# Attention layers of a small transformer: the first half's queries are made ahead of the keys, the key sums move to ScalarE's accumulator, and copies move between VectorE and ScalarE

## The diff under test

In each layer the query product is split by halves into two PSUM banks; the first half's is issued ahead of the keys, and VectorE shifts it ahead of the keys' maximum. ScalarE takes the first half's query exponent ahead of the keys' exponents, sums the keys' exponents with `accum_out` (the four TensorE products for the key sums go, a VectorE addition comes), copies the second half's `Ekr` and both `Qf`. TensorE turns the first half's queries ahead of `mix`, and turns the second half's behind the first half's product with `Mm`; the second half's product stands behind the four small products of the feed-forward bias. In the norm ahead of the attention of layers 1 to 3 the first half is normed ahead of the second half's subtraction of the mean. `heads`, `wide`, `tile` are views; `step` counts an instruction and `step.settle()` waits for all so counted.

```diff
@@ -345,9 +345,10 @@
             return PS[:, (4, 7)[j], 0:P]
 
         ff_b1_ps = PS[:, 5, 0:HC]
-        k_ps, q_ps, v_ps, ctx_ps = (
-            PS[:, 2, 0:W], PS[:, 3, 0:W], PS[:, 4, 0:W], PS[:, 1, 0:P])
-        mix_ps, ksum_ps = PS[:, 2, 0:P], PS[:, 6, HC:HC + 1]
+        k_ps, v_ps, ctx_ps, mix_ps = PS[:, 2, 0:W], PS[:, 4, 0:W], PS[:, 1, 0:P], PS[:, 2, 0:P]
+
+        def q_ps(j):
+            return PS[:, (3, 6)[j], 0:P]
 
         def ekr_ps(j):
             return PS[:, (5, 7)[j], 0:P]
@@ -614,21 +615,31 @@
             experts(0)
             keep(LN_L1, back_ps, h_kept)
             act.wait_ge(l1_in, L1_DMAS * 16)
+
+            def query_exponent(l, j):
+
+                act.wait_ge(qe_ready, NJ * l + j + 1)
+                ac.activation(tile(Qe, j), tile(Qe, j), ACT.Exp, scale=QK_SCALE).then_inc(qexp_ready[j], 1)
+
             for l in range(LAYERS):
                 turned_out(ln_first(l))
+                query_exponent(l, 0)
                 act.wait_ge(kshift_ready, l + 1)
                 for j in range(NJ):
-                    ac.activation(tile(Ek, j), tile(k_ps, j), ACT.Exp, bias=kshift[:, 0:1]).then_inc(ek_ready[j], 1)
+                    ac.activation(tile(Ek, j), tile(k_ps, j), ACT.Exp, bias=kshift[:, 0:1],
+                                  accum_out=ksum[:, j:j + 1]).then_inc(ek_ready[j], 1)
                 act.wait_ge(v_made, l + 1)
                 ac.copy(Vt[:, :], v_ps).then_inc(v_read, 1)
-                act.wait_ge(qe_ready, l + 1)
-                for j in range(NJ):
-                    ac.activation(tile(Qe, j), tile(Qe, j), ACT.Exp, scale=QK_SCALE).then_inc(qexp_ready[j], 1)
+                act.wait_ge(ekr_made[1], l + 1)
+                ac.copy(tile(Ekr, 1), ekr_ps(1)).then_inc(ekr_ready[1], 1)
+                query_exponent(l, 1)
+                act.wait_ge(qt_made[0], l + 1)
+                ac.copy(tile(Qf, 0), qt_ps(0)).then_inc(qt_read[0], 1)
                 act.wait_ge(mix_made, l + 1)
                 act.wait_ge(kinv_ready, l + 1)
                 ac.activation(Mm[:, :], mix_ps, ACT.Copy, scale=kinv[:, 0:1]).then_inc(mm_ready, 1)
-                act.wait_ge(qt_made[0], l + 1)
-                ac.copy(tile(Qf, 0), qt_ps(0)).then_inc(qt_read[0], 1)
+                act.wait_ge(qt_made[1], l + 1)
+                ac.copy(tile(Qf, 1), qt_ps(1)).then_inc(qt_read[1], 1)
                 ac.preload_act_table(ACT.Gelu)
                 turned_out(ln_second(l))
                 act.wait_ge(ff_b1_ready, l + 1)
@@ -708,7 +719,7 @@
             step(ve.tensor_tensor(turn[:, 1:2], turn[:, 3:4], turn[:, 6:7], ALU.mult))
             step(ve.tensor_scalar(turn[:, 2:3], turn[:, 6:7], ROUND, None, ALU.mult))
 
-            def measure(n, srcs, guard, made, count, before=None, between=None):
+            def measure(n, srcs, guard, made, count, between=None, ahead=None):
 
 
                 k = measured(n) + 1
@@ -718,7 +729,7 @@
                     ve.bn_stats(mom[:, NS * j:NS * (j + 1), :].rearrange("p s k -> p (s k)"),
                                 srcs[j].rearrange("p (s d) -> p d s", s=NS)).then_inc(moments[j], 1)
 
-                def centre(j):
+                def centre(j, ahead=None):
                     c = slice(NS * j, NS * (j + 1))
                     dve.wait_ge(moments[j], k)
                     m2 = mom[:, c, 2]
@@ -730,14 +741,14 @@
                             ve.tensor_scalar(var[:, 1, c], m2, EPS * EPS / (1 + EPS) * D, None, ALU.add).then_inc(
                                 guarded2[j], 1)
                         ve.tensor_scalar(var[:, 0, c], m2, EPS * D, None, ALU.add).then_inc(guarded[j], 1)
+                    if ahead:
+                        ahead()
                     ve.tensor_tensor(cols(tile(Cen, j)), cols(srcs[j]), wide(mom[:, c, 1], NS),
                                      ALU.subtract).then_inc(centred[j], 1)
 
                 for j in range(NJ):
-                    if before:
-                        before(j)
                     spread_of(j)
-                    centre(j)
+                    centre(j, ahead if j else None)
                     if between and j < NJ - 1:
                         between(j)
 
@@ -958,27 +969,26 @@
             for l in range(LAYERS):
                 if l:
                     n = ln_first(l)
-                    measure(n, [fdown_ps(j) for j in range(NJ)], EPS, fdown_made, l, between=residual(fdown_ps, l, 0))
-                    norm(n, 0, Xn, normed[0])
+                    measure(n, [fdown_ps(j) for j in range(NJ)], EPS, fdown_made, l, between=residual(fdown_ps, l, 0),
+                            ahead=lambda: norm(n, 0, Xn, normed[0]))
                     residual(fdown_ps, l, 0)(1)
                     norm(n, 1, Xn, normed[1])
                     turned_out(n)
 
-                dve.wait_ge(k_made, l + 1)
-                ve.tensor_reduce(kshift[:, :], k_ps, AX_X, ALU.max, negate=True).then_inc(kshift_ready, 1)
-
-                dve.wait_ge(q_made, l + 1)
-                ve.tensor_reduce(qs[:, 0, :], heads(q_ps), AX_X, ALU.max).then_inc(qmax_ready, 1)
-                dve.wait_ge(qmax_ready, l + 1)
-                ve.tensor_tensor(heads(Qe[:, :]), heads(q_ps), wide(qs[:, 0, :], NH, DH), ALU.subtract).then_inc(
-                    qe_ready, 1)
-
-                for j in range(NJ):
-                    dve.wait_ge(ekr_made[j], l + 1)
-                    ve.tensor_copy(tile(Ekr, j), ekr_ps(j)).then_inc(ekr_ready[j], 1)
-
                 def head_part(k, j):
                     return qs[:, k, j * HEADS:(j + 1) * HEADS]
+
+                def head_shifted(j):
+
+                    dve.wait_ge(q_made, NJ * l + j + 1)
+                    step(ve.tensor_reduce(head_part(0, j), heads(q_ps(j)), AX_X, ALU.max))
+                    step.settle()
+                    ve.tensor_tensor(heads(tile(Qe, j)), heads(q_ps(j)), wide(head_part(0, j), HEADS, DH),
+                                     ALU.subtract).then_inc(qe_ready, 1)
+
+                def head_sum(j):
+                    dve.wait_ge(qexp_ready[j], l + 1)
+                    ve.tensor_reduce(head_part(1, j), heads(tile(Qe, j)), AX_X, ALU.add).then_inc(qsum_ready[j], 1)
 
                 def head_inverse(j):
                     dve.wait_ge(qsum_ready[j], l + 1)
@@ -989,19 +999,24 @@
                     ve.tensor_tensor(heads(tile(Qn, j)), heads(tile(Qe, j)), wide(head_part(2, j), HEADS, DH),
                                      ALU.mult).then_inc(qn_ready, 1)
 
-                for j in range(NJ):
-                    dve.wait_ge(qexp_ready[j], l + 1)
-                    ve.tensor_reduce(head_part(1, j), heads(tile(Qe, j)), AX_X, ALU.add).then_inc(qsum_ready[j], 1)
+                head_shifted(0)
+                dve.wait_ge(k_made, l + 1)
+                ve.tensor_reduce(kshift[:, :], k_ps, AX_X, ALU.max, negate=True).then_inc(kshift_ready, 1)
+                head_shifted(1)
+                head_sum(0)
                 head_inverse(0)
+                dve.wait_ge(ekr_made[0], l + 1)
+                ve.tensor_copy(tile(Ekr, 0), ekr_ps(0)).then_inc(ekr_ready[0], 1)
+                head_scaled(0)
+                dve.wait_ge(ek_ready[1], l + 1)
+                step(ve.tensor_tensor(kinv[:, :], ksum[:, 0:1], ksum[:, 1:2], ALU.add))
+                step.settle()
+                ve.reciprocal(kinv[:, :], kinv[:, :]).then_inc(kinv_ready, 1)
                 dve.wait_ge(ctx_made, l + 1)
                 ve.tensor_tensor(Cm[:, :], ctx_ps, headmask[:, :], ALU.mult).then_inc(cm_ready, 1)
-                head_scaled(0)
-                dve.wait_ge(ksum_made, l + 1)
-                ve.reciprocal(kinv[:, :], ksum_ps).then_inc(kinv_ready, 1)
+                head_sum(1)
                 head_inverse(1)
                 head_scaled(1)
-                dve.wait_ge(qt_made[1], l + 1)
-                ve.tensor_copy(tile(Qf, 1), qt_ps(1)).then_inc(qt_read[1], 1)
                 n = ln_second(l)
                 measure(n, [att_ps(j) for j in range(NJ)], EPS, att_made, l + 1)
                 dve.wait_ge(ff_b1_made, l + 1)
@@ -1290,7 +1305,10 @@
                     keep_warm(WARM_LAYERS, PS[:, 3, :])
 
                 te.matmul(k_ps, bd1[:, l, 1, :], both(ln1_b[:, l, :]), start=True, stop=False)
-                te.matmul(q_ps, ln1_b[:, l, :], both(bd1[:, l, 0, :]), start=True, stop=False)
+                for j in range(NJ):
+                    if l:
+                        pe.wait_ge(xb_ready, 2 * NJ * l)
+                    te.matmul(q_ps(j), ln1_b[:, l, :], bd1[:, l, 0, :], start=True, stop=False)
                 if l == 0:
                     for j in range(NJ):
                         pe.wait_ge(h_kept[j], 1)
@@ -1303,17 +1321,17 @@
                     return te.matmul(k_ps[:, j * P:(j + 1) * P], bd1_g[:, l, 1, :], tile(XT, j), start=False,
                                      stop=j > 0)
 
-                def rows_of(dst, w, j):
```

(43 more changed lines are left out.)

## The computation

```python
def _linear_attn(x, Wq, Wk, Wv, Wo, bo):
    split = lambda t: t.reshape(b, n, HEADS, DH).transpose(0, 2, 1, 3)   # 8 heads of 8
    scale = DH ** (-0.25)
    q = jax.nn.softmax(split(x @ Wq) * scale, axis=-1)    # over the 8 features of a head
    k = jax.nn.softmax(split(x @ Wk) * scale, axis=-2)    # over the 256 tokens
    v = split(x @ Wv)
    context = jnp.einsum('bhnd,bhne->bhde', k, v)
    out = jnp.einsum('bhnd,bhde->bhne', q, context)
    out = out.transpose(0, 2, 1, 3).reshape(b, n, dm)
    return out @ Wo + bo

def _forward(x, ...):
    for i in range(4):
        h = _layernorm(x, ln1_g[i], ln1_b[i])
        x = x + _linear_attn(h, Wq[i], Wk[i], Wv[i], Wo[i], bo[i])
        h = _layernorm(x, ln2_g[i], ln2_b[i])
        x = x + (jax.nn.gelu(h @ W1[i] + b1[i], approximate=False) @ W2[i] + b2[i])
    return x
```

## The kernel as it stood

| what | before |
|---|---|
| median of 3 runs (lowest to highest) | 132.6 us (131.78 to 132.73) |
| the profiled execution: its own time, its span on the slowest core | 131.46 us, 129.6 us |
| busy share PE, DVE, ACT, POOL | 92%, 65%, 56%, 27% |
| one layer, from one first reading of `att` to the next (71.14 to 84.75 and 84.75 to 98.36 in the chain) | 13.61 us |
| share of the chain that ended last: PE, DVE, issue, ACT | 68%, 18%, 5%, 3% |

### Profiler output for the unedited kernel

One profiled execution on the slowest core, in us unless ns is written; L12 is line 12 of the kernel. 1 busy time (PEld: TensorE's weight loads), 2 busy tenths in 40 slices (PEclk: granted clock), 3 DMA queues, 4 the chain that ended last, 5 costly groups with the idle time before them and its releaser, 6 DMA issues.

```text
span 129.6 us, 2282 instructions; the slowest of 8 cores (128.5 to 129.6 us)
## 1 busy us (share of the span) xinstructions
PE 118.9 (92%) x744; PEld 83.6 (64%) x744; DVE 84.8 (65%) x351; ACT 73.1 (56%) x155; POOL 34.7 (27%) x62
## 2 busy tenths in 40 slices
PE   5799999999999999997999899889997999999992
PEld 1472857558657756775777686668676857657751
DVE  3875496787961466878657866876697586351461
ACT  5303499668999932753635281548145525959610
POOL 6975500472029306403300422040304040000000
PEclk9999999999999999999999999999999999999999
DMA  2989998800000000000000000000000000000001
GB/s 65 187 223 287 301 311 293 329 25 0 0 3 0 5 0 0 3 0 5 0 0 0 0 0 0 5 0 0 3 0 5 0 0 0 0 0 3 5 0 40
DMA packets 2254, 6.80 MB, mean 52 GB/s; under 512 B 673, under 2 KB 1089, under 8 KB 1730
## 3 DMA queue, kind: packets, MB, share of 16 engines
q1 hardware_dynamic: 2208, 6.65, 17.3%
q0 software_dynamic: 32, 0.00, 0.0%
q10 hardware_dynamic: 2, 0.00, 0.0%
HBM read 6.52 MB, written 0.13 MB: 51 GB/s over the span
## 4 chain that ended last, share of the span: by engine, by line
PE 68%; DVE 18%; issue 5%; DMA 3%; ACT 3%; POOL 1%; ACTq 0%; DVEq 0%; POOLq 0%
PE PS L1197 12%; PE PS L1209 9%; PE PS L1374 4%; PE PS L1078 4%; DVE mom L718 4%; PE PS L1367 3%; DMA pp_i<-in_itok 3%; PE PS L1115 3%; PE PS L1032 3%; PE PS L1051 2%; PE PS L1307 2%; PE PS L1330 2%; DVE var L732 2%; DVE Xn L753 2%; DVE Cen L733 2%
## 5 line engine op out<-in xcount | busy, mean ns | idle before, releaser
L447 POOL TENSOR_TENSOR rt<-var,power 128x2 f32<-128x2 f32 x28 | 19.1, 695 | 60.4 <-DVE var L732 43.4
L562 ACT ACTIVATE Hd<-PS,moev 128x512 f32<-128x512 f32 x32 | 19.9, 696 | 4.4 <-PE PS L1197 4.1
L1209 PE MATMUL PS<-Hd,w2m 128*64 128x256 f32 x128 | 16.2, 388 | 0.1
L1032 PE MATMUL PS<-warm 128*128 128x512 bf16 x40 | 12.9, 430 | 1.5 <-DVE warm L653 1.5
L1197 PE MATMUL PS<-SA,w1h 128*128 128x512 f32 x32 | 13.3, 416 | 0.0
L904 DVE SCALAR_TENSOR_TENSOR Tmp<-PS,moev,Wb 128x256 f32<-128x256 f32 x12 | 5.8, 484 | 11.2 <-PE PS L1209 8.5
L1197 PE MATMUL PS<-SA,w1l 128*128 128x512 f32 x32 | 12.7, 395 | 0.0
L1209 PEld LDWEIGHTS PS<-Hd,w2m 128*64 128x64 f32 x128 | 8.5, 136 | 5.7 <-ACT Hd L562 1.7
L718 DVE BATCH_NORM_STATS2 mom<-PS 128x6 f32<-128x128 f32 x24 | 7.1, 295 | 7.2 <-PE PS L1374 4.1
L493 ACT COPY XT<-PS 128x128 f32<-128x128 f32 x9 | 2.4, 265 | 11.6 <-PE PS L1078 11.6
L1078 PE MATMUL PS<-ident,Xn 128*128 128x128 f32 x20 | 6.5, 327 | 2.4 <-DVE Xn L753 2.0
(11 more groups left out here) (231 smaller groups left out, 257.5 us busy)
## 6 DMA issues: line engine op xcount, KB each, us to landing
w1r<-in_w1e SPq DMA_DIRECT2D x2, 1024.0 KB, 13.0
w2m<-in_w2e SPq DMA_DIRECT2D x2, 512.0 KB, 13.6
bd<-in_bd SPq DMA_DIRECT2D x1, 1024.0 KB, 12.2
f<-in_f SPq DMA_DIRECT2D x1, 1024.0 KB, 14.4
wa<-in_wa SPq DMA_DIRECT2D x1, 386.5 KB, 5.0
f<-in_f SPq DMA_DIRECT2D x1, 256.0 KB, 14.9
rows<-in_rows SPq DMA_DIRECT2D x1, 256.0 KB, 15.2
early<-in_early SPq DMA_DIRECT2D x1, 157.0 KB, 2.5
```

The source lines that it names most:

```text
L447: gp.tensor_tensor(rt[:, slot, c], var[:, slot, c], power[:, c], ALU.pow).then_inc(done[j], 1)
L562: ac.activation(Hd[:, i % HBUFS, c, :], up_bank(e, c), ACT.Gelu if m == 0 else ACT.Relu, bias=b1a[:, m, e, c:c + 1]).then_inc(up_read, 1)
L1032: te.matmul(where, warm[:, 0:P], warm[:, :], start=True, stop=True)
L1209: ins = te.matmul(down_slot(e)[s * D:(s + 1) * D, :], w2m[m][:, e, c * D:(c + 1) * D], Hd[:, i % HBUFS, c, s * S:(s + 1) * S], start=(c == ...
```

## On the chip

Slower: a run takes 1.6% more time than it did.

The changed kernel took 134.12 us (median of 4 runs, 133.87 to 134.54) against 132.24 us for the kernel before on the same chip: ratio 1.0162, 95% interval 1.0116 to 1.0209, so slower. The ratio is estimated from the executions; the quotient of the two medians, 1.0142, lies inside its interval.

The account below looks back on a forecast made before the run. The prediction took each layer's serial chain through TensorE, VectorE and ScalarE as the bound. A layer ending 0 to 0.15 us later made 0 to 0.6 us over four layers, hence 132.8 us, between 131.3 and 134.0.

Parts of the forecast that it names:

- what bounds the layer, and who pays: Each layer: a serial chain through TensorE, VectorE and ScalarE; keys' maximum no earlier, first half wins 0.26 us, second half pays.
- a layer ends 0 to 0.15 us later: End of each layer: VectorE's second-half reading, 85.36 us before, moves to about 85.5, perhaps 0.1 less; four layers 0 to 0.6 us.
- The row from the first product to the second reading: Behind Mm: first product, second half's turn, ScalarE copy and second product, 84.0 + 0.47 + 0.33 + 0.26 + 0.47 = 85.5 us.
- may add a little: ScalarE's exponents: the accumulated sums might lengthen them a little; no size was given, as no profile row priced it.
- the rival: Second half read no later, first half's 0.26 us carried through four layers, 0.1 us more at norms: 1.4 us faster, about 131.2.

## Looking back

### Why the prediction was wrong

**The main cause.** The kernel became slower (132.24 to 134.12 us, ratio 1.0162) because TensorE's order behind `mix` was changed: the second half's queries are turned only behind the first half's product with `Mm`, copied on ScalarE, and multiplied behind the bias products. VectorE reads the second half of `att` 0.95 us after the first instead of 0.61. And TensorE, busy 2.98 us of the 4.2 us around these readings instead of 3.36, loses its full clock for some 3 us in single layers on single cores. With only that order put back the changed kernel took 131.98 us, 0.5% over the kernel before instead of 1.6%, and a layer 13.58 us against 13.92; with only that order moved into the kernel before (and the second half's copy moved to ScalarE), it took 134.97 us, 2.6% over. Both directions name the same edit. The 0.5% that stays with the old order is not in the layers, and its cause is open.

**Right: what bounds the layer, and who pays.** The prediction said that the keys' maximum would come no earlier, that the first half could win at most 0.26 us, and that the second half would pay for it, since the next norm's work stands behind its reading. The maximum came 0.06 us later, not earlier (0.38 us in the first layer, where 0.09 us of it reached the first reading of `att`), and the second half did pay.

**Wrong in size: the second half's later reading.** The step "a layer ends 0 to 0.15 us later" measured 0.31 us (9.21 us into the layer against 8.90). The row from the first product to the second reading was priced well (1.4 to 1.5 us forecast, 1.48 measured, 86.19 to 87.67). What failed was its start: Mm, the context times the output weights scaled by the inverse key sums, was taken to stay where it was, so that the first product would begin 0.26 us sooner and pay for most of that row. Mm began 0.18 us later in the layer (7.31 us against 7.13), and the product only 0.07 us sooner (7.73 against 7.80). Of the 0.18, 0.06 lies ahead of the keys' maximum (the second half's norm, which waits for GpSimd, came 0.05 later) and 0.12 between the maximum and Mm, where the accumulators stand: without them Mm began at 7.22 us, so they make about 0.09 of it.

**Left without a price: the accumulators.** The prediction said that they "may add a little". The exponent itself kept its length, but each brought a further instruction of 0.19 us that reads the accumulator, and two exponents now start 0.36 us apart instead of 0.26. Added alone to the kernel before, they cost 0.16 us a layer and 0.45% in all; taken out of the changed kernel (its key sums left out), they gave back 0.09 us a layer and no time in all: there the last layer was 0.36 us longer than the others, and more cores lost their clock.

**A layer's 0.31 us, added up.** Without the new order and without the accumulators (key sums left out) a layer of the changed kernel took 13.49 us, 0.12 less than before the change. The accumulators bring it to 13.58, the new order to 13.92. So the rest of the change did win, and the order alone took nearly three times as much.

**Missed: TensorE's clock.** The prediction put the clock at nothing: it summed waits as if the clock stayed full. In each of the four executions of the changed kernel the slowest core had a mean clock of 0.984 to 0.987; in the profiled one this core ran part of a layer at 0.50, which cost it 1.17 us. Four further warm-up products a layer (products whose result nothing reads), in TensorE's idle times, left the layer at 13.92 us but kept every core at a mean clock of 0.996 or more, and the time fell to 0.90% over the kernel before. So of the 1.6%, about 0.9% is the path and about 0.7% the clock; the two intervals (1.0116 to 1.0209 and 1.0061 to 1.0119) just overlap, so the parting is rough. The clock is no second cause beside the order: it fell in every kernel that has the new order and no added warm-up products, with accumulators or without, and no core fell below a mean of 0.990 in those with the old order.

**The range and the rival.** The forecast of 132.8 us, and its upper bound of 134.0, missed both: the path was worth about +1.3 us on cores at full clock instead of 0 to 0.6, and the clock came on top. The way out that was named, 1.4 us faster through the first half, could not come, since the first half's reading came only 0.03 us earlier in its layer and the second half's later.

### What to carry to other kernels

Where the next stage reads two halves in turn, what counts is when the later one is ready: bringing the first half forward at the cost of the second's row lengthens the stage. A reordering that adds waits to TensorE is to be priced twice, once along the path and once in the granted clock of every core, because the slowest core alone sets the time. A sum that moves from TensorE into an accumulator of ScalarE is not free if the exponent is on the chain, even where the products that go were hidden.

### What the runs showed of the hardware that was not expected

The clock fell without any long pause of TensorE: in the layer of the changed kernel in which core 4 fell to 0.50, TensorE's longest idle times ahead of the fall were 0.46 us (ahead of the first product with Mm) and 0.60 us (ahead of the second norm's turn). On which core it falls changes from one execution to the next.

The accumulator's reading is an instruction of its own on ScalarE, 0.19 to 0.20 us, which overlaps the end of the exponent in front of it: the two exponents start 0.36 us apart with it and 0.26 without, and the copy of V behind them starts 0.70 us after the first exponent instead of 0.52 (kernel before, core 5: 79.87 and 80.39).

With the keys' sums left out, VectorE waited longer for GpSimd's power in the last layer (0.61 us instead of 0.25), with the same instruction and shape, on every core. The power's own recorded length is 0.74 us in the last layer as in the others. The data differ, but no run shows that they are the cause.
